# First attention: output of odd halves in step 13, rows turned in the next half, maxima turned in step 14, 52 unit maxima in the last half

## What was changed

In the halves of the first attention the maxima of the next half end one step earlier (`END_M` 13) and are turned one step earlier (`MT_STEP` 14). The output in odd halves is made in step 13 instead of 11; its rows are normalised in step 15 and turned in step 1 of the next half (in the last half in steps 14 and 15). In even halves the rows of the output of step 5 are normalised and turned in steps 7 and 8, as before. Of unit 0's 64 blocks of maxima, 52 instead of 40 are made in the last half, 12 instead of 24 in the tail. The second turn of unit 0's maxima and the sending of its rows move from the tail into the graph's first unit (round 3), whose values are now loaded in the first attention and made in rounds 0 and 1.

```diff
...
         LAST = HALVES - 1
         SCORES = 2 * HALF_STEPS
         PJ_ORDER = [(qk, j) for j in range(2) for qk in (1, 0)]
-        V_STEP, FIRST_M, END_M, MT_STEP = 4, 2, 14, 15
+        V_STEP, FIRST_M, END_M, MT_STEP = 4, 2, 13, 14
         UNIT_PJ = {(HALVES - 2, 7): (0, 0), (HALVES - 2, 11): (0, 1), (HALVES - 1, 5): (1, 0), (HALVES - 1, 9): (1, 1)}
-        FIRST_U, WITHIN = 3, 40
-        TAIL = (WITHIN, WITHIN + 7, WITHIN + 13, BLOCKS)
-        FO = {0: 5, 1: 11}
-        FT = {0: 8, 1: 14}
+        FIRST_U, WITHIN = 3, 52
+        TAIL = (WITHIN, WITHIN + 4, WITHIN + 8, BLOCKS)
+        FO = {0: 5, 1: 13}
+
+        def turned_at(hh, s):
+
+            even = hh % 2 == 0 and hh
+            if even and s == 1:
+                return hh - 2
+            if even and s == 8 or hh == LAST and s == HALF_STEPS - 1:
+                return hh - 1
+            return None
+
+        def normed_at(hh, s):
+
+            if hh % 2 == 0 and hh and s == 7:
+                return hh - 1
+            if hh % 2 and s == (HALF_STEPS - 2 if hh == LAST else HALF_STEPS - 1):
+                return hh - 1
+            return None
+
         MROWS = 4 * D16
         def between(hh, s, k):
...
                             at = P // 2 * odd + MROW_B + k
                             sp.dma_start(units.ks[w][at:at + 1].bitcast(F32).rearrange("o i (t n) -> o (i t) n", n=P),
                                          minus[0:QUAD * KB].bitcast(F32)).then_inc(minus_in, D16)
+
+                def values_load():
+
+                    sp.wait_ge(up_ready, 4)
+                    sp.dma_start(units.wv[:], wvd[0]).then_inc(units.v_in, D16)
+                    sp.dma_start(xu[:], node[0]).then_inc(units.v_in, D16)
                 def batch(b):
                     if b == BATCH - 1:
...
                         unit_spill(1, 1)
                     x1_store(NCHUNK * b)
+                    if b < BATCH - 1:
+                        maxima(2 * b + 2)
+                    else:
+                        values_load()
                     node_store(NCHUNK * b)
                     load_rows(NCHUNK * b + 1)
-                    if b < BATCH - 1:
-                        maxima(2 * b + 2)
                 sp.wait_ge(padded, 2)
                 maxima(0)
...
                 unit_stack(1, 1)
                 node_store(BATCH * NCHUNK - 1)
                 unit_minus(1)
-                send_maxima_rows(sp, units, 0, 1)
                 sp.wait_ge(minus_in, 8 * D16)
                 sp.wait_ge(x1_out, BATCH * NCHUNK * D16)
                 sp.wait_ge(stored, BATCH * NCHUNK * D16)
...
                         score(hh, 2 * s)
                         fill(hh, s, 0)
                         if hh < LAST and s == V_STEP:
-                            pe.wait_ge(mt_copied, hh + 1)
+                            if q == 0 and hh:
+                                pe.wait_ge(ft_copied, hh - 1)
+                            else:
+                                pe.wait_ge(mt_copied, hh + 1)
                             values(hh + 1)
                         if hh < LAST and s == MT_STEP:
-                            if hh:
+                            if q:
+                                pe.wait_ge(fo_copied, hh)
+                            elif hh:
                                 pe.wait_ge(ft_copied, hh)
                             else:
                                 pe.wait_ge(v_copied, hh + 2)
...
                             else:
                                 pe.wait_ge(v_copied, hh + 2)
                             output(f)
-                        if hh and s == FT[q]:
-                            pe.wait_ge(fo_copied, f + 1)
-                            turn_rows(f)
+                        turn = turned_at(hh, s)
+                        if turn is not None:
+                            if turn == hh - 2:
+                                pe.wait_ge(mt_copied, hh + 1)
+                            else:
+                                pe.wait_ge(fo_copied, turn + 1)
+                            turn_rows(turn)
                         score(hh, 2 * s + 1)
                         fill(hh, s, 1)
                         if s:
...
                     half(hh)
                 contexts(LAST, HALF_STEPS - 1)
                 pe.wait_ge(ft_copied, LAST)
-                unit_turn(0)
+                unit_turn()
                 for p in range(TAIL[0], TAIL[1]):
                     unit_maxima(p)
                 pe.wait_ge(units.mt_copied, 1)
...
                 turn_rows(LAST)
                 for p in range(TAIL[2], TAIL[3]):
                     unit_maxima(p)
-                pe.wait_ge(ft_copied, HALVES)
-                unit_turn(1)
             @block.scalar
             def _(act):
...
                                     values(hh + 1)
                                 if hh and s == FO[q] + 1:
                                     root(f)
-                                if hh and s == FT[q]:
-                                    turned(f)
+                                turn = turned_at(hh, s)
+                                if turn is not None:
+                                    turned(turn)
                                 if s % KB == 1 and (hh or s > 1):
                                     context_copy(NCHUNK * hh + s // KB - 1)
                             for kind, w, n in between(hh, s, k):
...
                 for hh in range(HALVES):
                     half(hh)
                 context_copy(NCHUNK * HALVES - 1)
-                unit_turned(0)
+                unit_turned()
                 root(LAST)
                 turned(LAST)
-                unit_turned(1)
             @block.vector
             def _(dve):
...
                                 inverses_turned(g)
                         if hh and s == FO[q]:
                             rows_out(f)
-                        if hh and s == FT[q] - 1:
-                            rows_norm(f)
+                        norm = normed_at(hh, s)
+                        if norm is not None:
+                            rows_norm(norm)
                         drain(hh, s, 1)
-                        if hh < LAST and s == MT_STEP - 1:
+                        if hh < LAST and s == END_M - 1:
                             maxima_final(hh + 1)
                 for q in range(2):
...
         PLAN = {2: ("turn", 0, 1), 8: ("output", -1, 0), 11: ("project", 2, 0), 14: ("project", 2, 1), 17: ("project", 2, 2),
                 20: ("project", 2, 3), 24: ("output", -1, 1), 30: ("values", 1, 0), 34: ("values", 1, 1), 50: ("turn", 1, 0)}
-        FIRST_PLAN = {**PLAN, 2: ("values", 0, 0), 4: ("values", 0, 1)}
+        FIRST_PLAN = {**PLAN, 0: ("values", 0, 0), 1: ("values", 0, 1), 3: ("turn", 0, 1)}
+        del FIRST_PLAN[2]
         LAST_PLAN = {**PLAN, 63: ("output", 0, 0)}
         def rounds_of(u):
...
                 def load_values(w):
                     c, value_at = w // BATCH, (w // BATCH + 1) // 2 * BATCH + w % BATCH
-                    if w:
-                        sp.wait_ge(v_ready, 2 * w)
+                    sp.wait_ge(v_ready, 2 * w)
                     sp.wait_ge(stored, NCHUNK * D16 * (w + 1))
                     sp.dma_start(wv[:], row(wvd, c)).then_inc(v_in, D16)
                     sp.dma_start(xv[:], row(node, value_at)).then_inc(v_in, D16)
...
                         load_projection(u + 2)
                     if u < LAST:
                         load_values(u + 1)
+                    maxima_rows(u, 1)
                     if u:
-                        maxima_rows(u, 1)
                         rows_of(NG * u - 1)
                     if 0 < u < LAST:
                         stack(u + 1, 1)
...
                         rows_of(NG * u + 2)
                         spread(NG * u + 2)
-                load_values(0)
                 for u in range(UNITS):
                     unit(u)
                 store(LAST, 0)
...
                     nc.gpsimd.tensor_tensor(cn[:, 1, c], cn[:, 1, c], cn[:, 0, c], ALU.add).then_inc(cn_done, 1)
                 def unit(u):
-                    if u:
-                        split_maxima(u, 1)
+                    split_maxima(u, 1)
                     if u < LAST - 1:
                         for n in range(PJ - 1):
                             split(u + 2, n)
...
```

More of the change, by code:

```diff
@@ L61 @@
 D16 = 16
-Units = namedtuple("Units", "qs ks mx2 mx m32 mpart stacked mx_final mt_ready mt_copied mp_done mrow")
+Units = namedtuple("Units", "qs ks mx2 mx m32 mpart xv wv stacked mx_final mt_ready mt_copied mp_done mrow v_in")
 STACK = 4 * len(TERMS) * D16
@@ L147, in program @@
                       sb("mx2_b", [P, 2 * BLOCKS]), sb("mx_b", [P, 2 * PIECES]), sb("m32_b", [PIECES, P]),
-                      sb("mpart", [PIECES, 2, P], F32R), [sem("b_stacked0"), sem("b_stacked1")], sem("b_mx_final"),
-                      sem("b_mt_ready"), sem("b_mt_copied"), sem("b_mp_done"), [sem("b_mrow0"), sem("b_mrow1")])
```

(30 more changed lines are left out.)

## The program it belongs to

```
x = x + attention(layernorm(x))       # 8 heads, 64 features of q and k, 16 of v, bias by distance
x = x + graph(layernorm(x))

def attention(x):
    q, k, v = split(x @ W_qk), x @ W_v
    dots = q @ k.T / 8 + conv[:, clip(j - i, -10, 10) + 10]
    return softmax(dots) @ v @ W_out + b_out

def graph(inputs):                    # nodes[-1] = inputs
    for c in range(6):
        q, k, v = ew[c] * (earlier nodes @ We + be)
        nodes[c] = act_w[c] * mha(q, k, v, Wq[c], Wk[c], Wv[c], Wo[c]) + q
    return layernorm(nodes[5], ln_g, ln_b)
```

## Where the time went without the edit

| | |
|---|---|
| median of 3 runs | 3216.39 us (3213.2 to 3227.56) |
| the profiled execution | 3224.36 us, span 3222.5 us |
| granted TensorE clock, mean of the span | 0.964 |
| TensorE busy | 2925.9 us (91%) |
| VectorE busy | 2415.2 us (75%) |
| ScalarE busy | 2145.9 us (67%) |
| GpSimd busy | 380.4 us (12%) |

### Its profile

How to read it: one execution, slowest core, us unless ns; L and a number is a source line. 1 busy time by engine, 2 the same in 40 slices (tenths; PEclk the granted TensorE clock), 3 DMA queues, 4 the chain that set the end, 5 groups by cost and what they waited for, 6 DMA issues and landing times. The chain is left out here.

```text
span 3222.5 us, 49154 instructions
## 1 busy us (share of the span) xinstructions
PE 2925.9 (91%) x19007; PEld 1308.3 (41%) x19007; DVE 2415.2 (75%) x3075; ACT 2145.9 (67%) x2683; POOL 380.4 (12%) x322
## 2 busy tenths in 40 slices
PE   5698998989869999999999999999999999999994
PEld 4365555555433333333333333333333333333331
DVE  5654555556578888888888888888888888888843
ACT  1154555545427777777777777777777777777783
POOL 0000000000001111111111111011111111111114
PEclk9699999999969999999999999999999999999996
DMA  6000000001342534443444354434534443444302
GB/s 175 17 11 1 27 2 11 18 20 43 71 81 61 111 96 104 86 96 94 95 95 106 94 109 73 102 95 87 109 94 108 77 101 94 89 105 101 59 22 87
DMA packets 144399, 243.90 MB, mean 76 GB/s; under 512 B 56562, under 2 KB 92934, under 8 KB 140838
## 3 DMA queue, kind: packets, MB, share of 16 engines
q1 hardware_dynamic: 143590, 238.67, 33.2%
q10 hardware_dynamic: 576, 2.10, 0.2%
HBM read 163.82 MB, written 74.10 MB: 74 GB/s over the span
## 5 line engine op out<-in xcount | busy, mean ns | idle before, releaser
L1569 ACT ACTIVATE pt_b<-ps_max 128x1024 f32<-128x1024 f32 x1516 | 1492.0, 1025 | 366.3 <-PE ps_max L1440 360.0
L1594 DVE TENSOR_REDUCE mx_b<-ps_pair 128x2 f32<-128x1024 f32 (+1 forms) x989 | 1193.7, 1207 | 164.1 <-PE ps_pair L1426 155.0
L1475 PE MATMUL ps_ctx<-pt_b,vs 128*32 128x512 f32 x6144 | 818.9, 605 | 3.8 <-ACT c_b L1558 3.5
L1594 DVE TENSOR_REDUCE mx_b<-ps_misc 128x1 f32<-128x512 f32 x989 | 677.9, 685 | 147.5 <-PE ps_misc L1426 128.4
L1440 PE MATMUL ps_max<-qs,ks 50*128 50x512 f32 x3032 | 781.5, 436 | 4.7 <-PEq L549 4.1
L1426 PE MATMUL ps_pair<-ks,qs 48*128 48x512 f32 x1955 | 511.8, 457 | 84.2 <-DVE mx_b L1594 84.2
L1440 PEld LDWEIGHTS ps_max<-qs,ks 50*128 50x128 f32 x3032 | 352.9, 185 | 343.8 <-ACT pt_b L1569 250.5
L1426 PE MATMUL ps_misc<-ks,qs 48*128 48x512 f32 x989 | 441.6, 447 | 7.2 <-DVE mx_b L1594 0.3
L930 ACT ACTIVATE pt<-ps_max,cb 128x512 f32<-128x512 f32 x338 | 213.5, 685 | 256.8 <-PE ps_max L776 200.7
L1426 PEld LDWEIGHTS ps_pair<-ks,qs 48*128 48x128 f32 x1955 | 207.7, 184 | 363.8 <-DVE mx_b L1594 333.7
L1426 PEld LDWEIGHTS ps_misc<-ks,qs 48*128 48x128 f32 x989 | 182.9, 185 | 333.9 <-DVE mx_b L1594 254.4
(11 more groups left out here) (194 smaller groups left out, 2296.3 us busy)
## 6 DMA issues: line engine op xcount, KB each, us to landing
partd<-part SPq DMA_DIRECT2D x22, 2048.0 KB, 9.4
qs<-partd SPq DMA_DIRECT2D x288, 128.0 KB, 5.7
ks<-partd SPq DMA_DIRECT2D x288, 128.0 KB, 6.7
xv<-node SPq DMA_DIRECT2D x24, 512.0 KB, 5.5
xf<-node SPq DMA_DIRECT2D x24, 512.0 KB, 4.7
node<-nt_b SPq DMA_DIRECT2D x48, 256.0 KB, 2.1
rec_b<-invd SPq DMA_DIRECT2D x368, 32.0 KB, 1.8
xq<-node SPq DMA_DIRECT2D x22, 512.0 KB, 3.7
```

Source lines behind the costliest of these rows:

```text
L1475: ins = pe.matmul(psO[SLOT * i:SLOT * i + SLOT, :], vs[u % 2][:, kb, QUAD * (s // HALF_STEPS) + i], pt[:, (QUAD * S + i) % ENTRIES], start ...
L1569: act.activation(pt[:, e:e + 2].rearrange("p k n -> p (k n)"), at[:], ACT.Exp, scale=SCALE_B).then_inc(exp_done, 1)
L1594: nc.vector.tensor_reduce(mx2[:, at:at + n], (psP, psX)[p % 2][:, 0:CHUNK * n].rearrange("p (h n) -> p h n", h=n), AX.X, ALU.max).then_inc ...
```

## Measured

Change in run time: -1.7%.

| | before | after |
|---|---|---|
| median | 3217.62 us (4 runs) | 3163.24 us (4 runs, 3161.27 to 3165.4) |
| ratio | | 0.9827, 95% interval 0.9803 to 0.9851 |
| span of the profiled execution | 3222.5 us | 3163.4 us |
| granted TensorE clock, mean | 0.964 | 0.974 |
| TensorE busy | 2925.9 us | 2896.4 us |

The change saves 54.4 us by the medians, and 59.1 us between the two profiled spans.

A forecast was written before the change was run, and what follows sets the result against it. The prediction took TensorE to bound the first attention. Its terms, 19.8 + 14 + 13.7 + 16 + 2 - 3.5 - 3, gave 59 us, of which it kept 56: 3160 us, 3140 to 3185 us in 8 of 10 cases.

The forecast's parts named there:

- The four output waits: In the four odd halves, TensorE's waits for GpSimd's normalised contexts before the output of step 11 all go, saving 19.8 us.
- The low clock: Behind the output waits, 3.6 us lost in the last half; if the other odd halves lose the same, 14 us return.
- Seven boundary waits: At seven half boundaries the first score's waits of about 2 us, read as late maxima rows, go: 13.7 us together.
- The tail: Block ends with the minus rows behind the last row chain, issue and landing near 935 us, saving 16 us.
- Twelve more maxima in the last half: In the last half, scores wait for exponentials behind two maxima, at an estimated 0.3 us each, costing 3.5 us.
- Denser maxima in the other halves: In the other halves of the first attention, the denser maxima may cost 3 us.
- Values loaded earlier: In the graph, earlier values may save 2 us more.

## Review

### Why the prediction was right, and where its steps missed

The main cause of the gain is that TensorE no longer waits in the first attention for what was not ready: in odd halves for GpSimd's normalised contexts (19.8 us), at half boundaries for the rows of maxima (13.7 us); and that the low clock behind these waits, an estimated 30.8 us, is gone with them but for 1.8 us. With the output alone put back into step 11 the kernel took 3199.76 us, 36.5 us more than as changed; with the end of the maxima and their turn alone put back by one step it took 3193.18 us, 29.9 us more. The forecast of 3160 us had this cause, and 3163.24 us were measured; but four of its seven terms had the wrong size. They are off by some +15 us (the clock), -7 us (the tail), -8 us (the twelve maxima) and, in the profiled executions, -5 us (the graph), and that these nearly cancel is luck.

- *The four output waits go, 19.8 us.* Right: 1.2 us are left, in the tail, and they came back as 19.7 us with the output in step 11.
- *The low clock gives back 14 us.* Too small: it is about 29 us. I had taken 3.6 us for each of the four odd halves from one window of 30 us in the last half, which starts at 880 us and so cuts off the beginning of the low clock, and nothing for the boundaries. Over all windows of 20 us of before from 170 to 730 us, 1 minus the clock gives 25.6 us lost, and 5.2 us more from 870 to 890 us; after the change all windows from 170 to 810 us stand at 1.00, and one behind them at 0.91 (1.8 us). With the output back in step 11 and most of its wait filled with 16 multiplications the clock stayed at 1.00 where it had been 0.83 over 20 us with the wait left idle, and odd halves were 2.5 to 3.5 us shorter. So here the low clock came from TensorE's idle time; this was seen in the one execution with a trace, the fastest of four. The Trainium skill ("TensorE: Matmul & The Clock Gate", section "HAM oscillation — how this bites in real kernels") says that when TensorE waits long enough for data between bursts of multiplications its clock is throttled again, and the next burst starts cold; the traces agree, with an output of 2.05 us behind the idle wait and 1.16 us behind the filled one.
- *Seven boundary waits go, 13.7 us, as the rows of maxima were still on their way.* Right: none is left, and with the maxima ended and turned one step later again seven came back, 14.0 us together. The traces show the way of the rows. Before, at the last boundary, the last of four transfers is issued at 814.9 us and lands 1.9 us later, just ahead of the score. These are VectorE's second half of the rows, the issue of the transfers, and the score that waited:

```profile
812.77 0.28 DVE L1002 TENSOR_TENSOR mhl<-ps_misc,mhl 32x128 fp32r<-32x128 f32 x1
813.08 2.41 SPq L573 DMA_DIRECT2D mr<-mhl  x4
...
816.87 0.96 PE L769 MATMUL ps_max<-qs,ks 64*128 64x512 f32 x6 [1.96 <-issue]
```

  After, the issue begins at 755.63 us and the score at 761.34 us, 5.7 instead of 3.8 us later, and it waits for nothing.
- *The tail saves 16 us, since the block then ends with the minus rows (four small transfers) and these follow the last row chain (output, normalising, turn and store of the last 512 rows).* The step that failed is that this chain and its last transfers run free. They queue behind the 24 stack transfers of 128 KB (unit 0's `qs` and `ks`), with which the DMA engines are busy almost until the end of the block: about 30 us behind the last half, in both kernels (to 941 us before, to 887 us after). The tail after: VectorE waits for the store of the row chunk, and the node store and minus rows are issued at 879 us, hardly earlier behind the last half than before (22.1 against 23.6 us); VectorE's last maximum ends at 884.0 us, then nothing but DMA is left to wait for, and the next block begins at 889.4 us.

```profile
876.03 1.12 DVE L1084 TENSOR_SCALAR x<-x,mv_a,rs_a 128x128 f32<-128x128 f32 x4 [3.73 <-DMA x1d<-x]
...
879.04 0.34 SPq L601 DMA_DIRECT2D node<-nt  x1
879.42 2.41 SPq L632 DMA_DIRECT2D ks<-minus  x4
...
883.80 0.21 DVE L1104 TENSOR_TENSOR mx_b<-mx_b 128x32 f32<-128x32 f32 x1
```

  DMA issues from 872 to 889 us after (transfer, count, KB each, median us to landing), and the DMA share (last column but one) of 864 to 884 us after:

```profile
node<-nt SPq DMA_DIRECT2D x1, 256.0 KB, 9.2
ks<-minus SPq DMA_DIRECT2D x4, 16.0 KB, 8.1
```

```profile
864.00:884.00 20.00, 6.54 (x24) 3.37 (x22) 13.70 (x26) 0.80 (x2) 0.00 (x0) 0.50 1.05 142
```

  So the tail became 8.6 us shorter, not 16. The trace of before had shown the queue already: there the minus rows, issued from 934.6 us, took 6.6 us to land, where the forecast had issue and landing end near 935 us.

```profile
ks<-minus SPq DMA_DIRECT2D x4, 16.0 KB, 6.6
```

  The Trainium skill ("DMA: Bandwidth & Descriptors", section "Issuing engines are not separate DMA queues") says that all DMAs, whichever engine starts them, run on the same 16 engines and interleave; the trace agrees, with 8.1 us for four transfers of 16 KB behind the stacks, against 1.9 us for four of 8 KB ahead of them.
- *Twelve more maxima in the last half cost 3.5 us.* Too small: with 40 instead of 52 there the half took 84.1 instead of 95.6 us, 11.5 us for twelve. I had priced only a longer wait for exponentials and left out TensorE's own work (5.6 us) in a stage that I had called bound by TensorE. As the tail gives back 4.2 us for it, the kernel with 40 is faster by 5 us. In the last half, which became 1.8 us longer, this hid the end of the output wait of 5.6 us and of the low clock.
- *Denser maxima in the other halves cost 3 us.* No run undid this alone. The saved waits and the estimated clock (53.5 us) account for the 54.4 us of the first seven halves; a cost of 3 us cannot be told apart in that.
- *Values loaded earlier save 2 us in the graph.* No saving is seen: from the graph's first instruction to the end it took 3.2 us longer. Its first 60 us ran at a lower clock, 0.81 instead of 0.86:

```profile
951.70:1012.00 60.30, 54.68 (x301) 24.54 (x301) 46.94 (x58) 41.04 (x51) 6.41 (x5) 0.86 0.25 89
```

```profile
889.40:950.00 60.60, 57.02 (x282) 24.58 (x283) 44.85 (x55) 38.48 (x50) 6.05 (x6) 0.81 0.23 79
```

  That cannot be read as a price of the change. The changed kernel and its four variants have the same graph, and it took 2270.0 to 2277.5 us in their traces (2270.8 us before). Nor does the length of TensorE's wait ahead of it tell the clock: after the change it was 8.2 us, before it 4.1 us, but with the output back in step 11 it was 8.6 us, and the clock was higher than in both:

```profile
926.45:987.05 60.60, 56.52 (x312) 24.48 (x312) 48.50 (x59) 41.86 (x54) 6.85 (x6) 0.91 0.23 79
```

  What the earlier values are worth stays open.

### What to carry to other kernels

Where one engine bounds a stage, find the one or two points per round at which it waits for a chain of other engines or for a DMA, and move the consumer to where the chain has ended: here the output two steps later and the maxima's end and turn one step earlier were worth some 36 and 30 us, each by undoing it alone. Price such a wait with the low clock behind it, from windows around every wait, not one. Before work is moved out of a tail, see what else ends there: here the DMA engines were full until 887 us, and work moved into a stage bound by TensorE cost more (11.5 us) than the tail gave back (4.2 us).

### What was not expected of the hardware

A wait of 2 us at a half boundary could be followed by a lower clock too, but not each time: with the maxima ended and turned one step later again the windows behind the boundaries into halves 2, 4 and 6 stood at 0.91 and those behind the boundaries into halves 1, 3 and 5 at 1.00, with waits of 1.95 to 2.3 us at all six; before the change the windows behind the latter had 0.83 to 0.86. No run here tells what decides it. And a change of ScalarE's table cost 1.28 us each way, with no gap of more than 0.03 us around it: with the output back in step 11 a wait of 2 us for exponentials stood behind that change, which the same change two steps later, or at step 12 in the kernel before, did not have.
